# Update gate in eight columns and candidate products second, in the first half of a recurrence

## The edit

In steps that are not packed, the update gate gets three bias products in 8 columns in place of one in 24, and 16 products in place of 8: those with the high part follow the reset gate's, those with the low part come last, behind the candidate's. VectorE's zsum scan is left out, and ScalarE takes the tanh from the bank. Packed steps are as before.

```diff
--- before.py
+++ after.py
@@ -594,8 +594,12 @@
                 else:
                     act.wait_ge(r_mm, v(u + 1))
                     a.activation(d0n[:, :, 3], bR[:, 0:8], ACT.Tanh, scale=half_inv).then_inc(r_act, 1)
-                act.wait_ge(z_sum, v(u + 1))
-                a.activation(tz[:], zsum[:, :, 2], ACT.Tanh, scale=half_inv).then_inc(z_act, 1)
+                if packed:
+                    act.wait_ge(z_sum, v(u + 1 - NARROW))
+                    a.activation(tz[:], zsum[:, :, 2], ACT.Tanh, scale=half_inv).then_inc(z_act, 1)
+                else:
+                    act.wait_ge(z_mm, v(u + 1))
+                    a.activation(tz[:], bZ[:, 0:8], ACT.Tanh, scale=half_inv).then_inc(z_act, 1)
                 act.wait_ge(n_sum, v(u + 1))
                 a.activation(d1h[:, :, 0], nsum[:, :, 5], ACT.Tanh, scale=inv).then_inc(n_act, 1)
 
@@ -859,11 +863,10 @@
             flat = lambda ap: ap.rearrange("p o c -> p (o c)")
             scan = lambda o, d0, d1: nc.vector.tensor_tensor_scan(flat(o), flat(d0), d1, 0.0, ALU.mult, ALU.add)
 
-            def gates(v, u, packed):
-
-                if packed:
-                    dve.wait_ge(r_mm, v(u + 1))
-                    scan(rsum[:], d0z[:], bR[:, 0:24]).then_inc(r_sum, 1)
+            def gates(v, u):
+
+                dve.wait_ge(r_mm, v(u + 1))
+                scan(rsum[:], d0z[:], bR[:, 0:24]).then_inc(r_sum, 1)
                 dve.wait_ge(z_mm, v(u + 1))
                 scan(zsum[:], d0z[:], bZ[:, 0:24]).then_inc(z_sum, 1)
 
@@ -964,8 +967,8 @@
                 late = L == T or (L == 0 and Lp == T)
                 for s in range(U):
                     own = unit(s, L_P, L, Lp)
-                    if recurrence:
-                        gates(v, s, side_by_side(s, L, Lp))
+                    if recurrence and side_by_side(s, L, Lp):
+                        gates(v, s)
                     un = unit(s, L_T, L, Lp)
                     if un and late and not (s == 0 and Lp == P):
                         join(v, s - 1, *un)
@@ -1223,8 +1226,16 @@
                 for c in range(3):
                     mm(bR[:, 0:8], SI[:], gblk[:, u % U, 0, :, c], start=(c == 0), stop=False, skip_group_check=True)
 
-            def update_in(v, u):
-                past(pe, z_sum, v(u))
+            def update_in(v, u, packed, after_packed):
+                if after_packed:
+                    pe.wait_ge(z_sum, v(u - NARROW))
+                else:
+                    past(pe, z_act, v(u))
+                if not packed:
+                    for c in range(3):
+                        mm(bZ[:, 0:8], SI[:], gblk[:, u % U, 1, :, c], start=(c == 0), stop=False,
+                           skip_group_check=True)
+                    return
                 mm(bZ[:, 0:24], SI[:], gblk[:, u % U, 1].rearrange("p o c -> p (o c)"), start=True, stop=False,
                    skip_group_check=True)
 
@@ -1259,33 +1270,42 @@
                                           start=False, stop=(k == KC - 1 and wp == 1), skip_group_check=True)
                     return last
 
+                def one_part(bank, g, part):
+
+                    for m in range(KC):
+                        o = m * B
+                        for k in range(KC):
+                            for wp in range(2):
+                                last = mm(copies(bank, wide // B)[:, :, o:o + B], w(g, m, k, wp),
+                                          h[:, k, :, part].unsqueeze(1).broadcast_to([P, wide // B, B]), start=False,
+                                          stop=(part == 1 and k == KC - 1 and wp == 1), skip_group_check=True)
+                    return last
+
+                def candidate():
+
+                    for m in range(KC):
+                        o = m * 24
+                        for k in range(KC):
+                            for wp in range(2):
+                                last = mm(bN[:, o:o + 24].rearrange("p (b d c) -> p b d c", d=2, c=3)[:, :, :, 0:2],
+                                          w(2, m, k, wp), h[:, k, :, 1:3].unsqueeze(2).broadcast_to([P, B, 2, 2]),
+                                          start=False, stop=(k == KC - 1 and wp == 1), skip_group_check=True)
+                    return last
+
                 if packed:
                     pe.wait_ge(h_rdy, v(u + 1))
                     side(bR, 0).then_inc(r_mm, 1)
+                    side(bZ, 1).then_inc(z_mm, 1)
+                    candidate().then_inc(n_mm, 1)
                 else:
 
                     pe.wait_ge(hi_new, v(u + 1))
-                    for part in (2, 1):
-                        if part == 1:
-                            pe.wait_ge(h_rdy, v(u + 1))
-                        for m in range(KC):
-                            o = m * B
-                            for k in range(KC):
-                                for wp in range(2):
-                                    last = mm(copies(bR, wide // B)[:, :, o:o + B], w(0, m, k, wp),
-                                              h[:, k, :, part].unsqueeze(1).broadcast_to([P, wide // B, B]), start=False,
-                                              stop=(part == 1 and k == KC - 1 and wp == 1), skip_group_check=True)
-                    last.then_inc(r_mm, 1)
-                side(bZ, 1).then_inc(z_mm, 1)
-
-                for m in range(KC):
-                    o = m * 24
-                    for k in range(KC):
-                        for wp in range(2):
-                            last = mm(bN[:, o:o + 24].rearrange("p (b d c) -> p b d c", d=2, c=3)[:, :, :, 0:2],
-                                      w(2, m, k, wp), h[:, k, :, 1:3].unsqueeze(2).broadcast_to([P, B, 2, 2]),
-                                      start=False, stop=(k == KC - 1 and wp == 1), skip_group_check=True)
-                last.then_inc(n_mm, 1)
+                    one_part(bR, 0, 2)
+                    one_part(bZ, 1, 2)
+                    pe.wait_ge(h_rdy, v(u + 1))
+                    one_part(bR, 0, 1).then_inc(r_mm, 1)
+                    candidate().then_inc(n_mm, 1)
+                    one_part(bZ, 1, 1).then_inc(z_mm, 1)
 
 
             def project(v, ms):
@@ -1407,13 +1427,13 @@
                         if un:
                             stage(v, s, *un)
                     if recurrence:
-                        update_in(v, s + 1)
+                        update_in(v, s + 1, L == T, side_by_side(s, L, Lp))
                         if L == T:
                             reset_in(v, s + 1, L == T, side_by_side(s, L, Lp))
                         candidate_in(v, s + 1)
 
             reset_in(counter(0), 0, False, False)
-            update_in(counter(0), 0)
+            update_in(counter(0), 0, False, False)
             candidate_in(counter(0), 0)
             schedule(pe, iteration)
 
```

## What the kernel has to compute

```python
def cell(h, x):
    gi = x @ W_ih + b_ih
    gh = h @ W_hh + b_hh
    i_r, i_z, i_n = jnp.split(gi, 3, axis=-1)
    h_r, h_z, h_n = jnp.split(gh, 3, axis=-1)
    r = jax.nn.sigmoid(i_r + h_r)
    z = jax.nn.sigmoid(i_z + h_z)
    n = jnp.tanh(i_n + r * h_n)
    h_new = (1.0 - z) * n + z * h
    return (h_new, h_new)
...
x = x + attention(recurrence(cond, x))
x = x + experts(cond2(x))
```

## Baseline

| | |
|---|---|
| time, median of 3 | 838.96 us (837.05 to 840.28) |
| profiled execution | 842.43 us, span 840.4 us |
| TensorE busy | 741.0 us, 88% |
| VectorE busy | 687.3 us, 82% |
| ScalarE busy | 473.3 us, 56% |
| chain that ended last | TensorE 62%, VectorE 21%, ScalarE 7%, issue 5% |

### Its profile

One profiled execution on the slowest core, in us unless ns is written; L12 is line 12 of the kernel. 1 busy time (PEld: TensorE's weight loads), 2 busy tenths in 40 slices (PEclk: granted clock), 3 DMA queues, 4 the chain that ended last, 5 costly groups with the idle time before them and its releaser, 6 DMA issues.

```text
span 840.4 us, 38036 instructions
## 1 busy us (share of the span) xinstructions
PE 741.0 (88%) x12926; PEld 647.6 (77%) x12926; DVE 687.3 (82%) x3700; ACT 473.3 (56%) x1792; POOL 278.3 (33%) x692
## 2 busy tenths in 40 slices
PE   4466899999999999999999999999999998737985
PEld 2134899998899999998999999999999986515343
DVE  3845788888888888888988888888999977647695
ACT  2544366666666666666666666666565555115311
POOL 2330333334333333344333333333333341012440
PEclk9877599999999999999999999999999998655899
DMA  7100000000000000000000000000000000000000
GB/s 254 28 1 2 3 15 12 12 12 12 12 25 12 12 12 12 12 12 15 3 16 23 12 12 12 12 12 0 3 0 0 0 0 2 0 0 1 1 19 32
DMA packets 13185, 13.54 MB, mean 16 GB/s; under 512 B 2300, under 2 KB 12376, under 8 KB 13144
## 3 DMA queue, kind: packets, MB, share of 16 engines
q1 hardware_dynamic: 13144, 13.01, 5.0%
HBM read 11.96 MB, written 1.05 MB: 15 GB/s over the span
## 4 chain that ended last, share of the span: by engine, by line
PE 62%; DVE 21%; ACT 7%; issue 5%; POOL 2%; SPq 1%; DMA 1%; DVEq 0%; POOLq 0%; ACTq 0%
PE bank_A L1326 8%; PE bank_M L1313 6%; PE bank_S L1313 5%; PE bank_Z L1257 4%; PE bank_R L1275 4%; PE bank_O L1338 4%; PE bank_N L1285 4%; PE bank_P L1299 4%; PE bank_R L1257 3%; PE bank_A L1329 3%; PE bank_O L1337 2%; PE bank_R L1224 2%; DVE hp L860 2%; DVE nsum L860 2%; DVE ar_x L1008 2%
## 5 line engine op out<-in xcount | busy, mean ns | idle before, releaser
L500 POOL TENSOR_TENSOR qb<-qT,cf 128x128 f32<-128x128 f32 x256 | 120.0, 475 | 123.2 <-DVE hp L891 90.7
L1326 PE MATMUL bank_A<-Cm,pr 128*128 128x64 f32 x768 | 128.8, 277 | 0.5 <-ACT As L614 0.3
L1326 PEld LDWEIGHTS bank_A<-Cm,pr 128*128 128x128 f32 x768 | 106.8, 193 | 18.0 <-DVE Cm L930 1.2
L614 ACT COPY As<-bank_A 128x192 f32<-128x192 f32 (+1 forms) x256 | 88.1, 344 | 37.5 <-PE bank_A L1329 35.8
L1257 PE MATMUL bank_Z<-hp,whp 128*128 128x32 f16 x2048 | 93.1, 184 | 0.0
L1338 PE MATMUL bank_O<-As 128*128 128x64 f32 x512 | 92.7, 263 | 0.0
L1275 PE MATMUL bank_R<-hp,whp 128*128 128x32 f16 x2192 | 84.5, 182 | 8.5 <-DVE hp L891 6.0
L1285 PE MATMUL bank_N<-hp,whp 128*128 128x16 f16 x2048 | 89.4, 173 | 0.0
L598 ACT ACTIVATE tz<-zsum 128x8 f32<-128x8 f32 x256 | 53.8, 210 | 45.4 <-DVE zsum L860 45.4
L1338 PEld LDWEIGHTS bank_O<-As 128*128 128x128 f32 x512 | 78.9, 194 | 0.4 <-issue 0.2
L1313 PE MATMUL bank_S<-ar_k,qb 128*128 128x128 f32 (+1 forms) x256 | 74.4, 373 | 5.0 <-POOL qb L500 4.9
(11 more groups left out here) (348 smaller groups left out, 2180.6 us busy)
## 6 DMA issues: line engine op xcount, KB each, us to landing
ar_att<-in_L_ffn_wg SPq DMA_DIRECT2D x8, 256.0 KB, 2.6
ar_att<-in_L_ffn_wu SPq DMA_DIRECT2D x8, 256.0 KB, 2.7
ar_att<-in_L_ffn_wd SPq DMA_DIRECT2D x8, 256.0 KB, 2.7
xtb<-in_x SPq DMA_DIRECT2D x4, 256.0 KB, 5.0
out<-ar_v SPq DMA_DIRECT2D x32, 32.0 KB, 1.8
ar_whh<-in_L_cond_W_hh SPq DMA_DIRECT2D x1, 768.0 KB, 4.5
ar_wih<-in_L_cond_W_ih SPq DMA_DIRECT2D x1, 768.0 KB, 6.2
cf<-in_consts SPq DMA_DIRECT2D x1, 571.0 KB, 4.8
```

Of the source, the lines that this page charges most:

```text
L500: g.tensor_tensor(qb[:, n % 4], qT[:, h, :, b].unsqueeze(1).broadcast_to([P, SM, U]), C["qmask"].unsqueeze(2).broadcast_to([P, SM, U]), AL ...
L614: a.copy(As[:, p, 0:w], bA[:, 0:w]).then_inc(at_cp, 1)
L1326: mm(bA[:, c * 64:(c + 1) * 64], pr[:, n % 2, c * P:(c + 1) * P], Cm[:, n % 2], start=True, stop=True)
```

## Expected

TensorE's queue was taken to bound many first-half steps, with small waits in the others. Added 32 us less 19 us absorbed left 13 us, less perhaps 1 us from the shorter chain: 12 us more, 851 us, range 841 to 861 us.

## On the chip

Run time went up by 3.0%.

The changed kernel takes 862.93 us (861.24 to 865.73, 4 runs), the one before 838.38 us (837.05 to 840.28, 4 runs): 24.5 us more, ratio 1.0296 with a 95% interval of 1.0268 to 1.0324. Forecast were 851 us and a range up to 861 us.

A forecast was written before the change was run, and what follows sets the result against it.

The forecast's parts named there:

- What bounds the kernel: First half: TensorE's own queue bounds many steps, about three of a block's eight; in the others TensorE waits a little.
- The price of a step: On TensorE's queue: eight products 0.20 us, two more bias products about 0.05 us, so 0.25 us a step.
- What absorbs it: TensorE's waits: nearly all of 9.3 us for the low part, some 7 us for the tanh, perhaps 3 us for queries.
- The steps that were summed: Added TensorE time if nothing absorbs it: 34 us over 137 steps, 32 us over the 127 steps; the sum took 32.
- What the order and the missing scan bring: Chain from state to state: zsum's removal and the earlier candidate scan shorten it, perhaps 1 us in all comes through.
- The other side, 835 us: If the state's chain bounds most steps: 16 us back against 12 us lost; faster by over 0.5% had chance 0.12.

## Afterwards

### Why the prediction was wrong

The direction held, and so did the price of the added products; the sum of what absorbs them did not. 12 us were forecast, 24.5 us were measured, and 862.93 us lies above the range. Step times here are medians over 15 blocks of the first half, from the start of one candidate's bias to the next; s = 0 to 7 counts the steps of a block.

- **What bounds the kernel: right in kind, too small in extent.** The prediction had TensorE as the limit in about three steps of a block. It was five that took the whole added time: s = 0 to 3 and 7 became 0.25 to 0.26 us longer each, s = 6 0.07 us.
- **The price of a step: right.** It had 0.20 us for eight products and 0.05 us for two bias products. Eight spare products ahead of the wait for the low part, in the kernel before, cost 0.20 us in each of these five steps, two spare bias products 0.05 us. Taking the two parts apart doubles the gate's time on TensorE, as it makes sixteen products of 32 columns out of eight of 32. The Trainium skill ("TensorE: Matmul & The Clock Gate", section "Wait — 56ns, not 53.3ns?") says that matmul starts are never closer than about 25 ns, however few the columns. The trace agrees: eight products of 32 columns in 0.20 us, 25 ns each.
- **What absorbs it: here it failed.** The prediction let 19 us of 32 us vanish in three waits: nearly all of 9.3 us for the state's low part, some 7 us of the wait for the reset gate's tanh and 3 us of that for the queries. The first was nearly right (9.3 us fell to 1.3 us). The second gave about 2.5 us and the third nothing (10.3 to 7.5 us, in 118 steps that are not packed where there were 122; 5.3 to 5.0 us). In the five steps that became longer the tanh starts when the reset gate's low-part products are through. The added eight stand ahead of these, so the tanh moves along with them: at s = 3 it is 24 products and 0.73 us from the first low-part product to the bias that waits for the tanh, in both kernels. At s = 5, where most of the wait for the tanh sits, and at s = 4, where that for the queries is, the wait for the low part stands in front and took the added work, and the later waits stayed. Only at s = 6, where weight rounding on ScalarE holds the tanh, did the wait for it cover the eight products: from the candidate's bias to the tanh it is 0.84 us before and 0.86 us after. The sum of idle time hid all that, and also that a step can't absorb more than the 0.25 us that were added to it. By the step times, 0.71 us of 2.0 us a block were absorbed, 12 us over the 137 steps, where 20 us had been forecast with the 1 us for order and scan.
- **The steps that were summed: a slip.** 32 us stands for 127 steps between 100 and 400 us, but 122 of them are not packed, and 15 more lie outside. For all 137 steps it is 34 us, as the prediction had it a line earlier. Of the 12.5 us between forecast and result about 8 us are the waits, 2 us these steps, and 2.5 us lie outside the blocks' medians.
- **What the order and the missing scan bring: small, as forecast.** The prediction had 1 us. The changed kernel without the update gate's high-part products takes 845.64 us, the kernel before with two spare bias products 845.36 us; by the block the former is 0.06 us shorter, 1 us in all, too little for the times to show. The order alone brings nothing: with the candidate put last again the changed kernel takes 861.42 us, and a block is 0.07 us shorter.
- **The other side, 835 us, did not come about**: no step but s = 4 got shorter (2.59 to 2.53 us).

So the main cause is the update gate's eight high-part products, and the place in which they stand. They are on TensorE's serial path, from the new high part to the low-part products, where six of eight steps have nothing to wait for. Taken out (that part of the gate left out), they give back 1.15 of the 1.29 us a block, and the kernel takes 845.64 us. Moved behind the candidate's products, with nothing left out, they give back 0.61 us a block and bring the kernel to 850.51 us, since TensorE waits there for the reset gate's tanh. Eight spare products of the same kind in the kernel before point the same way: 859.24 us ahead of the wait for the low part (837.44 us without them on that chip), 837.11 us behind the candidate's (839.95 us without them on that chip). But not all of this last difference is the wait for the tanh. Of the 0.88 us a block between the two places, 0.34 us lie in s = 4 and 5, which became shorter with the eight behind because the low part came earlier against TensorE; that shift was luck, and what brings it about is open. The move of the real products had none of it.

About 2.5 us are not in the blocks' medians: 17 x 1.29 us is 21.9 us, and 24.5 us were measured. In other kernels more is missing: without the high-part products the blocks have 2.4 us more than the kernel before and the time 8.2 us; with eight spare products ahead of the low part 15.6 and 21.8 us; with two spare bias products 3.4 and 7.9 us. The granted clock has a share in it. In the profiled executions the kernel before has one block that is 0.95 us too long, the changed one two that are 1.9 us too long, each beside a fall of the clock. And over whole executions the kernel without the high-part products had a mean clock of 0.923 to 0.924, the kernel before on that chip 0.931 to 0.938. Engine busy times, clock, DMA share and GB/s of the changed kernel in stretches of 2 us:

```profile
236.00:238.00 2.00, 1.78 (x43) 1.68 (x40) 1.53 (x6) 1.17 (x6) 1.76 (x5) 1.00 0.00 0
238.00:240.00 2.00, 1.65 (x46) 1.43 (x43) 1.27 (x10) 1.15 (x5) 0.49 (x2) 0.91 0.00 0
240.00:242.00 2.00, 2.00 (x29) 1.94 (x30) 1.31 (x10) 1.19 (x5) 0.57 (x3) 0.50 0.48 131
242.00:244.00 2.00, 2.00 (x40) 1.92 (x36) 1.18 (x9) 1.20 (x6) 0.27 (x1) 0.50 0.00 0
```

The clock is at 0.50 from 240 to 244 us, the lower of its two levels (1.2 GHz), after two stretches in which TensorE was busy 1.78 and 1.65 us of 2, in the waits of s = 4 and 5. Whether the change makes such falls more frequent is open, and so is the share: the two profiled spans differ by 21.8 us only, as other stages vary by some microseconds too. Behind the first two blocks of the first half, the profiles of the kernels without the high-part products, with eight more ahead of the wait for the low part and with two more bias products have three such falls each, those with the candidate last and with the high-part products moved behind the candidate's four each, and the two with eight spare products behind the candidate's none.

### What to carry to other kernels

Don't add up a trace's idle time as room for new work. Take the program order of the bounding engine step by step, and ask of each wait what it is held by. The first wait behind the new work covers it, by no more than that wait's length, and only in the steps that have it; a later wait covers what is left only if the thing waited for doesn't move along with the new work. On an engine that alternates with another one (here products, tanh, bias), put added work between the product that starts the other engine and the instruction that waits for it, not ahead of both. And judge a step by the distance of starts, as a short wait can hide behind the modelled end of the last matmul.

### What the runs showed of the hardware

- A wait of about 0.13 us on TensorE that neither the idle column nor the busy share shows: eight more products behind the candidate's lengthened that stretch by 0.07 us instead of 0.20 us (s = 3).
- With spare work in TensorE's waits the clock stayed at its higher level. The first line is 120 to 380 us of the changed kernel, the second of the kernel with eight spare products behind the candidate's (columns as above; the sixth number behind the span's length, 0.97 and 1.00, is the clock):

```profile
120.00:380.00 260.00, 253.15 (x6276) 246.29 (x6274) 196.22 (x1230) 160.03 (x691) 91.75 (x253) 0.97 0.04 13
```

```profile
120.00:380.00 260.00, 254.56 (x6565) 249.12 (x6560) 228.53 (x1436) 176.46 (x748) 99.41 (x277) 1.00 0.05 14
```

The kernel with eight ahead of the low part and eight behind the candidate's has 1.00 in this stretch too, the one with the eight ahead alone 0.98. That is one profile of each, so an observation and no cause.

- The wait for the low part at s = 5 comes from VectorE and GpSimd, which stand in each other's way. In the changed kernel, around the start of that step:

```profile
259.53 0.46 POOL L500 TENSOR_TENSOR qb<-qT,cf 128x128 f32<-128x128 f32 x1
259.55 0.49 DVE L864 TENSOR_TENSOR_SCAN h<-d0h,d1h 128x24 f32<-128x24 f32 x1
...
260.17 0.17 DVE L894 TENSOR_TENSOR hp<-h,hp 128x8 f16<-128x8 f32 x1
...
260.40 0.38 PE L1279 MATMUL bank_R<-hp,whp 128*128 128x32 f16 x8
...
260.58 0.81 ACT L625 ACTIVATE ar_att<-ar_att,wlim,wsi 128x512 f32<-128x512 f32 x1 [0.51 <-DVE wsi L957]
...
261.30 0.16 ACT L596 ACTIVATE d0n<-bank_R 128x8 f32<-128x8 f32 x1
...
261.52 0.23 PE L1227 MATMUL bank_R<-gblk,SI 128*128 128x8 bf16 x3 [0.34 <-ACT d0n L596]
```

VectorE's scan takes 0.49 us beside GpSimd's product, which started 0.02 us before it, and ends 0.05 us behind it; in steps without GpSimd beside it the same scan takes 0.18 us. The Trainium skill ("SBUF — State Buffer", section "SBUF: two separate sides") says that a VectorE operation with two inputs in SBUF and a GpSimd operation that reads SBUF exclude each other on a shared pair of ports, for the whole instruction; the 0.31 us more here agree with that. Which of the two has to wait isn't plain from the starts: in the second half of the same profile the product starts at 440.44 and the scan at 440.46, and the scan takes 0.17 us. Further on, the rows show the tanh's wait as the changed kernel has it: the low-part products start at 260.40, the rounding on ScalarE (L625) holds d0n until 261.30, and the bias starts at 261.52, 1.12 us behind.
